# All eight W2 transfers issued together behind attention, ahead of the stores of normalised rows and residual

## The edit

The loop of the first four W2 transfers, behind the wait for attention, runs over all eight, and the loop of the last four, behind the stores of rows and residual, is left out. The bytes, the waits and the other engines' programs are the same.

```diff
             eng.wait_ge(s_attended, TILES)
-            for e in range(E // 2):
+            for e in range(E):
                 eng.dma_start(W2[:, e, :, :], w2[e].rearrange("(h p) d -> p h d", p=P)).then_inc(s_w2_in, 16)
 
             xs4 = xs.rearrange("(t p) d -> p t d", p=P)
...
             for j in range(BPT):
                 eng.dma_start(o4[j], H[PADN * j:PADN * j + NP, :, :]).then_inc(s_residual_out, 16)
-            for e in range(E // 2, E):
-                eng.dma_start(W2[:, e, :, :], w2[e].rearrange("(h p) d -> p h d", p=P)).then_inc(s_w2_in, 16)
```

## What the kernel has to compute

```python
def reference(x, ...):
    h = _L0_tok_ref(x, ...)                                   # (64, 30, 256)
    h = h + _L0_attn_ref(_layernorm(h), w_q, w_k, w_v, w_o)
    h = h + _L0_ffn_ref(_layernorm(h), gate_w, gate_b, w1, b1, w2, b2)
    return h

def _L0_ffn_ref(x, gate_w, gate_b, w1, b1, w2, b2):           # E = 8, D = 256, H = 1024, TOPK = 2
    logits = x_flat @ gate_w.T + gate_b
    probs = jax.nn.softmax(logits, axis=-1)
    topk_vals, topk_idx = jax.lax.top_k(probs, TOPK)
    dense_gate = zeros((N, E)).at[arange(N)[:, None], topk_idx].set(topk_vals)
    h = jax.nn.relu(jnp.einsum('nd,edh->neh', x_flat, w1) + b1)
    y = jnp.einsum('neh,eho->neo', h, w2) + b2
    return jnp.einsum('ne,neo->no', dense_gate, y)
```

## Where the time went without the edit

| what | value |
|---|---|
| median of 3 runs | 487.25 us (485.65 to 489.26) |
| the profiled execution, its own time | 487.99 us |
| its span | 486.2 us |
| mean granted TensorE clock | 0.915 |
| TensorE matmuls busy | 430.4 us (89%) |
| chain that ended last, TensorE | 62% |
| SyncE issues four W2 (L449) | 147.66 us, over 5.55 us |
| SyncE issues four stores of rows (L454), with their waits | 153.25 us, over 27.88 us |
| SyncE issues four stores of the residual (L457) | 181.17 us, over 6.07 us |
| SyncE issues the other four W2 (L459) | 187.29 us, over 10.38 us |

### One profiled run, no edit

How to read it: one execution, slowest core, us unless ns; L and a number is a source line. 1 busy time by engine, 2 the same in 40 slices (tenths; PEclk the granted TensorE clock), 3 DMA queues, 4 the chain that set the end, 5 groups by cost and what they waited for, 6 DMA issues and landing times.

```text
span 486.2 us, 12141 instructions
## 1 busy us (share of the span) xinstructions
PE 430.4 (89%) x4106; PEld 387.3 (80%) x4107; DVE 235.1 (48%) x639; ACT 207.6 (43%) x601; POOL 239.5 (49%) x240
## 2 busy tenths in 40 slices
PE   5997668778877967799999999999999999999991
PEld 4886456667755757799999999999999999999990
DVE  1799999978985789313322322322322322322310
ACT  1004577798885477042343343343243243244230
POOL 1024766756631200515566566566566556556522
PEclk9999567998997557789999999999999999999997
DMA  8559900000007439901211122212122122122110
GB/s 324 161 144 367 413 36 2 4 3 3 3 3 255 135 105 233 333 14 25 42 26 32 36 35 33 40 32 32 35 36 31 35 39 32 32 36 32 25 18 0
DMA packets 26414, 39.22 MB, mean 81 GB/s; under 512 B 4428, under 2 KB 20460, under 8 KB 26124
## 3 DMA queue, kind: packets, MB, share of 16 engines
q1 hardware_dynamic: 18044, 29.94, 18.3%
q0 software_dynamic: 8288, 8.82, 11.0%
q10 hardware_dynamic: 48, 0.02, 0.0%
HBM read 30.74 MB, written 8.93 MB: 82 GB/s over the span
## 4 chain that ended last, share of the span: by engine, by line
PE 62%; DVE 8%; issue 3%; ACT 2%; DMA 2%; POOL 1%; POOLq 0%; DVEq 0%; ACTq 0%
PE PS L698 28%; PE PS L706 26%; PE PS L628 2%; PE PS L687 2%; ACT X L749 1%; PE PS L616 1%; DMA XG<-normed_rows,TAKE 1%; PE PS L605 1%; DVE ST L981 1%; POOL SM L908 1%; DVE W L1127 1%; DVE X L1138 1%; PE PS L573 1%; DMA out<-Y,GIVE 1%; DVE SM L1010 0%
## 5 line engine op out<-in xcount | busy, mean ns | idle before, releaser
L698 PEld LDWEIGHTS PS<-XGT,H 128*128 128x128 f32 x1184 | 140.6, 195 | 3.6 <-issue 1.8
L698 PE MATMUL PS<-XGT,H 128*128 128x128 f32 x1184 | 141.1, 278 | 1.2 <-ACT XGT L844 1.2
L943 POOL DMA_INDIRECT out<-Y,GIVE x37 | 87.5, 2366 | 93.7 <-DVE Y L1307 86.0
L1304 DVE TENSOR_TENSOR Y<-PS,B 128x256 f32<-128x256 f32 x37 | 15.7, 425 | 163.9 <-PE PS L706 163.9
L844 ACT ACTIVATE XGT<-PS 128x256 f32<-128x256 f32 x37 | 14.2, 384 | 161.9 <-PE PS L687 161.9
L706 PE MATMUL PS<-W,HT 128*128 x304 | 68.8, 379 | 0.0
L706 PE MATMUL PS<-W,QI 128*128 x288 | 65.2, 380 | 0.0
L1313 DVE COPY H<-W 128x2048 f32 x37 | 45.3, 1228 | 36.1 <-PE PS L698 33.9
L706 PEld LDWEIGHTS PS<-W,HT 128*128 128x128 f32 x304 | 56.4, 190 | 6.9
L706 PEld LDWEIGHTS PS<-W,QI 128*128 128x128 f32 x288 | 53.3, 190 | 6.6
L930 POOL DMA_INDIRECT XG<-normed_rows,TAKE x37 | 37.1, 1002 | 36.1 <-DVE TAKE L1289 22.2
(11 more groups left out here) (179 smaller groups left out, 507.4 us busy)
## 6 DMA issues: line engine op xcount, KB each, us to landing
W<-in_w SPq DMA_DIRECT2D x16, 1024.0 KB, 11.3
W<-in_xp SPq DMA_DIRECT2D x16, 320.0 KB, 3.0
normed_rows<-X SPq DMA_DIRECT2D x4, 512.0 KB, 3.2
out<-H SPq DMA_DIRECT2D x4, 480.0 KB, 7.7
W<-in_attn_w SPq DMA_DIRECT2D x1, 1024.0 KB, 7.9
B<-in_b SPq DMA_DIRECT2D x1, 1024.0 KB, 19.8
CO<-in_const SPq DMA_DIRECT2D x1, 649.5 KB, 9.2
W<-in_wt SPq DMA_DIRECT2D x1, 640.0 KB, 4.2
```

The costliest lines, as they stand in the source:

```text
L698: last = mm(psH[u][half][:, h, :], WB[:, u, k, c:c + P], XGT[:, u, k, :], start=k == 0, stop=k == KC - 1)
L943: pool.indirect_dma_start(out_rows, bass.IndirectOffsetOnAxis(ap=GIVE[:, t:t + 1], axis=0), Y[:, t % 2, :], None, bounds_check=B * NP - 1, ...
```

## Measured

The kernel now needs 0.7% less time.

| | before | after |
|---|---|---|
| median of 7 runs each | 486.13 us | 483.54 us |
| lowest to highest | 485.16 to 489.26 us | 481.17 to 484.30 us |
| profiled execution: span | 486.2 us | 482.2 us |
| mean granted TensorE clock in it | 0.915 | 0.927 |

The ratio of after to before is 0.993, with a 95% interval of 0.9903 to 0.9956: 3.4 us less, with 2.1 to 4.7 us as the interval (the medians themselves lie 2.6 us apart). The kernel is faster, by less than 1%.

What follows compares the result with a forecast made beforehand. TensorE was taken to bind the expert loop from about 203 us, its start held by the first gather. 487.25 - 2.0 (pause) - 3.0 (clock) = 482.3 us, set to 482.6 us for a possible clock dip; range 480.8 to 486.2 us.

Steps and rivals of the forecast that it cites:

- the three chances: For the whole kernel's time: 0.44 faster by over 1%, 0.49 within 1%, 0.07 slower by over 1%.
- From about 203 us TensorE binds, so that an earlier start of the loop is an earlier end.: Expert loop, from about 203 us to the end: TensorE is the bound, so starting the loop earlier ends the kernel earlier.
- The first gather holds the start of the loop, and W2 beside it makes it slow; without W2 it takes 3.0 us.: Ahead of the expert loop: the first gather takes 6.14 us beside W2's second half, 3.0 without, landing at 199.1 us.
- The pause of 2.0 us falls away.: Between filler matmuls and first gathered tile: TensorE's 1.96 us wait disappears because the gather lands under the filler.
- The clock then stays up and gives back 3.0 us.: First expert tile: without the pause the clock probably stays up; 32 W1 matmuls take 3.57 instead of 6.54 us.
- All of W2 is in by about 173 us, before the rows are ready to be stored, so that the moved half costs nothing where it goes.: Around 149 to 173 us: all 8.4 MB stream at 354 GB/s, delaying neither row stores nor residual.
- The sum, 2.0 + 3.0 = 5.0 us.: Whole kernel: pause and clock terms taken from 487.25 us give 482.3 us, set to 482.6 for a possible partial clock dip.
- The rival that I had named: Beside attention's tail: slow W2, some 12 us late, starts the loop about 6 us later, 493 us; slower by over 1%: 0.07.

## Afterwards

### Why the prediction was right, and where its sum was too large

The main cause of the gain: with the second half of W2 (4 MB) loaded earlier, the first gather of the expert loop no longer shares the DMA engines with it and takes about 3 instead of 6 us, and TensorE goes from its filler matmuls into the loop without a pause, at the full clock (1.00 instead of 0.56 over 202 to 206 us). In the profiles, the stretch from the first W2 issue to the end fell from 338.5 to 338.8 us in three executions of the kernel before to 333.4 and 334.3 us in two of the kernel after. The outcome, within 1%, had the largest of the three chances (0.49). All profiles together, times from the start of the span in us; "longer filler" is the kernel before with 68 instead of 48 filler matmuls, and "short pause" and "longer pause" are the kernel after in which TensorE also waits for the second gathered tile, or for the second gathered gate, before it turns the first tile:

| kernel profiled | first W2 issue | router's first matmul | pause ahead of the first gathered tile | first 32 matmuls with W1: start | they take | end | first W2 issue to end |
|---|---|---|---|---|---|---|---|
| before | 147.66 | 181.40 | 1.96 | 203.57 | 6.54 | 486.2 | 338.5 |
| before, second | 147.92 | 181.72 | 3.12 | 204.34 | 5.98 | 486.6 | 338.7 |
| before, third | 147.26 | 181.00 | 2.28 | 203.57 | 6.35 | 486.1 | 338.8 |
| before, longer filler | 150.54 | 184.18 | none | 206.41 | 3.81 | 486.2 | 335.7 |
| after | 148.80 | 182.54 | none | 202.39 | 3.81 | 482.2 | 333.4 |
| after, second | 147.13 | 181.37 | none | 201.61 | 3.81 | 481.4 | 334.3 |
| after, short pause | 147.38 | 181.12 | 1.60 | 202.67 | 3.81 | 482.5 | 335.1 |
| after, longer pause | 146.15 | 180.14 | 2.62 | 203.55 | 6.71 | 486.3 | 340.2 |

Point by point:

- *From about 203 us TensorE binds, so that an earlier start of the loop is an earlier end.* Right: from the first matmul with W1 to the end it is 279.8 us in the four profiles in which the clock stays up, whether that matmul starts at 201.61 or at 206.41 us. That the kernel before waits for the late half of W2 itself is ruled out by its own rows: the traffic ends soon after 206 us, and TensorE takes up the first product with W2 (L706) without a wait at 214.76 us.

```profile
206.00:210.00 4.00, 4.00 (x24) 4.00 (x23) 0.00 (x0) 0.00 (x0) 0.94 (x1) 0.59 0.09 27
```

```profile
214.76 3.62 PE L706 MATMUL PS<-W,HT 128*128 x16
```

- *The first gather holds the start of the loop, and W2 beside it makes it slow; without W2 it takes 3.0 us.* Right. From issue to landing the first gather took 6.1, 6.7, 6.5 and 6.2 us in the four profiles with W2 beside it, and 2.9, 3.0 and 3.0 us in three of the four without (the trace of the first profile after does not give it), and TensorE no longer waits for it. The Trainium skill ("DMA: Bandwidth & Descriptors", section "Issuing engines are not separate DMA queues") says that transfers started by SyncE and by GpSimd run on the same 16 DMA engines and interleave; these durations agree.
- *The pause of 2.0 us falls away.* Right: none in both profiles after, and 1.96 to 3.12 us in three before.
- *The clock then stays up and gives back 3.0 us.* Right in mechanism, a little large in size: I had set 6.54 us against the 3.57 us of later tiles, but the first tile takes 3.81 us at the full clock, instead of 5.98 to 6.54 us, so the term is 2.2 to 2.7 us. It is the pause that lowers the clock, not the traffic. With the pause filled by more filler and W2 still streaming at 354 GB/s, the matmuls took 3.81 us at a clock of 1.00. With the changed kernel made to pause for 2.62 us at 33 GB/s, they took 6.71 us, and the clock over those 4 us was 0.60. The Trainium skill ("TensorE: Matmul & The Clock Gate", "HAM oscillation — how this bites in real kernels") describes this: a wait for a transfer lets the clock fall, and the work behind the wait starts at the lower one. These runs agree in that; the waits in its example are about 3 to 5 us, while here the fall followed pauses of 1.96 to 3.12 us, and behind one of 1.60 us the clock stayed at 1.00.
- *All of W2 is in by about 173 us, before the rows are ready to be stored, so that the moved half costs nothing where it goes.* The time was wrong: the last W2 transfer, issued at 163.4 us, landed 13.0 us later, at 176.4 us, and the store of the first quarter of the rows, which the kernel before issued at 153.25 us, was issued at 166.37 us and landed at 177.6 us, behind W2. That did no harm, because the store of the last quarter was issued 33.1 us behind the first W2 issue in both (180.8 - 147.66 and 181.9 - 148.8). That nothing was lost is borne out by the first pair of profiles: 33.74 us from the first W2 issue to the router's first matmul in each of them. The second profile of the kernel after has 34.24 us, those of before 33.74 to 33.80 us, so half a microsecond in some executions is not excluded. A kernel that never loads the second half, which would price it alone, gave no time.
- *The sum, 2.0 + 3.0 = 5.0 us.* This step was too large against the timed runs. The profiles do show it from the first W2 issue on: the mean of the three before less that of the two after is 338.7 - 333.8 = 4.9 us. The timed runs show less: a ratio of 0.993 (0.9903 to 0.9956), which is 3.4 us, and in a second set of 12 runs after beside 29 before 0.9959 (0.9932 to 0.9986), which is 2.0 us (the medians lie 2.6 and 3.0 us apart). The predicted 482.6 us stood on a median of 487.25 us of three runs; over seven runs that median was 486.13 us. From this base the same forecast gain of 4.65 us gives 481.5 us, 2.0 us below the measured 483.54 us, so that it is in part luck that 482.6 us lies within 1 us of it: a base 1.1 us too high made up for a gain that was too large.

What stays open: where the other 1.5 to 3 us are in the timed runs. One part of the scatter is located: the first W2 issue, up to which these kernels do the same, lies between 146.15 and 150.54 us in the eight profiles, a spread of 4.4 us, as large as the whole gain. This makes single spans poor evidence, but it does not explain a difference of means. Two ways were not settled: that the pause or the fall of the clock is missing in some timed executions of the kernel before (it was there in three profiles of three), or that the kernel after is slower ahead of the change on the mean (its first W2 issues at 148.80 and 147.13 us do not show it).

Two things on record point to the first way without showing it. The three profiled executions of the kernel before took 487.95 to 488.35 us, and 24 of its 37 timed executions were faster than all three; what TensorE does in those, no profile shows. And the two other kernels with a timed set also gain less there than in their profiles from the first W2 issue on: the kernel before with a longer filler 1.2 instead of 3.0 us, the kernel after with the short pause 2.2 instead of 3.6 us, both against the same 29 runs of the kernel before as the second set above. A kernel before whose part behind the first W2 issue is shorter on the mean than in its three profiles would explain all of these at once.

The rival that I had named, W2 running slow beside attention and keeping the row stores back by some 12 us, for 493 us in all, did not come: W2 ran at 348 to 350 GB/s from 154 to 174 us, and the residual's stores were issued 33.51 us behind the first W2 issue (182.31 - 148.80) as before (181.17 - 147.66).

### What to carry to other kernels

Look at what the DMA queue does at the moment when the first small, dependent transfer of a stage is awaited: a bulk load whose data are needed only later can lengthen it, and belongs in a stretch where the DMA engines stand idle. Price a pause of TensorE together with the slower clock behind it, which here cost about as much again as the pause (2.2 to 2.9 us behind pauses of 1.96 to 3.12 us). And compare stages from the last point that the change does not touch: the part ahead of it scattered here by as much as the gain.

### What the runs showed of the hardware that was not expected

Pauses of TensorE of 1.96, 2.28, 2.62 and 3.12 us ahead of the expert loop were each followed by matmuls at the lower clock (6.54, 6.35, 6.71 and 5.98 us for the first 32); beside the one of 2.62 us only 33 GB/s moved, beside the others the second half of W2. Behind a pause of 1.60 us, in one profile, they took 3.81 us, as they did without a pause while W2 moved at 354 GB/s. From the first matmul with W1 to the end, the loop took 279.8 us in all four profiles without the fall (482.2 - 202.39, 481.4 - 201.61, 482.5 - 202.67, 486.2 - 206.41) and 282.3 to 282.8 us in all four with it, so that beside the fall the loop scatters by no more than half a microsecond.
